# Reordering the last pair of a two-layer graph block: kernel chain by batches, two kernels turned into one bank, last convolutions summed onto the attention's banks

## The edit

Only the last pair's part of each engine's program changes. Each step of the kernel chain (spreading the squares and norms, scaling, factors) is done for batch 0 and then batch 1. The two kernels are no longer mixed on VectorE: ScalarE scales each, and TensorE transposes both into one bank, the second accumulating on the first. The four attention products of the pair before go together, ahead of the Gram products. The last attention's results stay in their banks, and the last convolutions accumulate on them; GpSimd has put `x + bias` into the other input buffer, and one addition makes the output. Two chunks of the pair before are copied out of PSUM by ScalarE and added by GpSimd. The stores are issued in another order.

The core of the diff:

```diff
+        ATTEND_LAST = [(flat(gram[1][1]), ("y_lin", GP, LAST, 2)), (ring_bank("v_lo", 1), ("v_lo", C, LAST, 2)),
+                       (flat(rows), ("kl_sum", C, LAST, NC)), (flat(gram[0][0]), ("kT_lo", GP, LAST, 1))]
+        CONVOLVE_BEFORE = [(flat(gram[0][1]), ("kl_sum", C, LAST, C)), (ring_bank("v_lo", 2), ("v_lo", C, LAST, 3)),
+                           (ring_bank("v_lo", 3), ("v_lo", C, LAST, 4)), (flat(gram[1][0]), ("kT_lo", GP, LAST, 2))]
+        last_sq = [rows[:, 0, :], gram[0][1][:, 0, :]]
+        last_rn = [rows[:, 0, :], gram[0][1][:, 1, :]]
+        x_last, out_last = x_in[LAST % 2], x_in[1 - LAST % 2]
+        h_last, h1s_last = q_sb, [y[a][:, 0] for a in range(2)]
...
+                def store_last(made, n, q, c, src):
+                    sp.wait_ge(S[made], n)
+                    sp.dma_start(out_pairs[q][:, c, :], src[:, c, :]).then_inc(S[f"st_out_{c}"], 16)
+                store(before, 0)
+                store(before, 1)
+                store_last("late_out", 1, before, 2, x1)
+                store_last("last_out", 1, LAST, 0, out_last)
+                store_last("late_out", 2, before, 3, x1)
+                for c in (1, 2, 3):
+                    store_last("last_out", c + 1, LAST, c, out_last)
...
+            def spread_squares_last(b):
+                if b == 0:
+                    after(pe, "kl_sum", C, LAST - 1, C)
+                else:
+                    after(pe, "kl_mask", GP, LAST, 1)
+                    after(pe, "y_lin", GP, LAST, 1)
+                after(pe, "dg_g", C, LAST, NC * (b + 1))
+                spread(sq, "mm_bcg", last_sq, (b,))
+            def spread_norms_last(b):
+                after(pe, "sqb", 1, LAST, b + 1)
+                after(pe, "rn_ready", 1, LAST, b + 1)
+                spread(rn, "mm_bcl", last_rn, (b,))
+            def turn_k_last(b):
+                after(pe, "kg_scaled", C, LAST, NC * (b + 1))
+                after(pe, "kl_scaled", C, 0, NC * (b + 1))
+                for m in range(NC):
+                    for k in range(NC):
+                        dst = k_turned[b][:, m, k * P:(k + 1) * P]
+                        pe.transpose(dst, kg[b][:, k, m * P:(m + 1) * P], ident[:])
+                        mm = pe.matmul(dst, kl[b][:, k, m * P:(m + 1) * P], ident[:], is_transpose=True, start=False, stop=True,
+                                       skip_group_check=True)
+                mm.then_inc(S["mm_kt"], 1)
...
             def attend(p, js=range(C)):
                 for j in js:
                     b, k = divmod(j, NC)
-                    dst = free_bank("x1_ready", j, p)
+                    if is_last(p - 1):
+                        dst, read = ATTEND_LAST[j]
+                        after(pe, *read)
+                    else:
+                        dst = bank("x1_ready", j, p)
                     after(pe, "kT_lo", GP, p - 1, b + 1)
...
             def convolve(p, j, passes):
                 b, m = divmod(j, NC)
-                dst = free_bank("out_ready", j, p)
+                if is_last(p):
+                    dst, read = CONVOLVE_BEFORE[j]
+                    after(pe, *read)
+                else:
+                    dst = bank("out_ready", j, p)
                 after(pe, "h1_lo", C, p - 1, NC * (b + 1))
                 product(dst, lambda a, t: adj2[a][:, t, m * P:(m + 1) * P], lambda a, t: h1s[a][:, NC * b + t, :], NC, "mm_l", passes)
+            def convolve_last(j, passes):
+                b, m = divmod(j, NC)
+                after(pe, "x1_ready", C, LAST, j + 1)
+                for a, made in ((0, "h1_hi"), (1, "h1_lo")):
+                    after(pe, made, C, LAST, NC * (b + 1))
+                    for w, of in passes:
+                        if of == a:
+                            for t in range(NC):
+                                mm = pe.matmul(ATTEND_LAST[j][0], adj2[w][:, t, m * P:(m + 1) * P], h1s_last[a][:, NC * b + t, :],
+                                               start=False, stop=True, skip_group_check=True)
+                mm.then_inc(S["mm_l"], 1)
...
             def last_pair(passes):
+                before = LAST
                 project_y(LAST, L)
                 project_y(LAST, G, (0, 1, 2))
                 turn_k(LAST - 1)
                 project_y(LAST, G, (3,))
-                attend(LAST, (0,))
+                attend(before)
                 gram_products(LAST, 0)
-                attend(LAST, (1,))
-                gram_products(LAST, 1)
+                gram_products(LAST, 1, (0,))
                 mirror(LAST, 0)
-                attend(LAST, (2,))
+                gram_products(LAST, 1, (1,))
+                spread_squares_last(0)
                 mirror(LAST, 1)
-                attend(LAST, (3,))
                 project_v(LAST, (0,), False)
-                spread_squares(LAST)
+                spread_norms_last(0)
+                spread_squares_last(1)
                 project_v(LAST, (1,), False)
-                spread_norms(LAST)
-                project_v(LAST, (2, 3), False)
-                turn_k(LAST)
-                convolve(LAST, 0, passes)
+                spread_norms_last(1)
+                turn_k_last(0)
+                project_v(LAST, (2,), False)
                 attend(PAIRS, (0, 1))
-                convolve(LAST, 1, passes)
+                project_v(LAST, (3,), False)
+                turn_k_last(1)
+                convolve(before, 0, passes)
                 attend(PAIRS, (2, 3))
-                convolve(LAST, 2, passes)
-                convolve(LAST, 3, passes)
+                for j in (1, 2, 3):
+                    convolve(before, j, passes)
                 for j in range(C):
-                    convolve(PAIRS, j, passes)
+                    convolve_last(j, passes)
...
+            def scale_l_last(b):
+                after(act, "col_l", 4, LAST, 4 * (b + 1))
+                for k in range(NC):
+                    c = NC * b + k
+                    act.activation(kl[b][:, k, :], kl[b][:, k, :], ACT.Copy, scale=fac_l[:, c:c + 1]).then_inc(S["kl_scaled"], 1)
+            def stage_before(c):
+                after(act, "mm_l", C, LAST - 1, c + 1)
+                act.activation(h[:, c, :], CONVOLVE_BEFORE[c][0], ACT.Copy).then_inc(S["out_staged"], 1)
...
             def last_pair():
+                v_hi = lambda j: split_hi(LAST, "mm_v", "v_lo", v[0], "v_hi", (j,))
                 kernel_and_y(LAST)
-                copy_q(LAST, range(C))
-                split_hi(LAST, "mm_v", "v_lo", v[0], "v_hi", (0,))
-                copy_sq_rows(LAST)
-                for b in range(GP):
-                    clamp_distance(LAST, b)
-                    gauss(LAST, b)
-                split_hi(LAST, "mm_v", "v_lo", v[0], "v_hi", (1,))
-                normalise_h1(LAST - 1, (0,))
+                copy_q(LAST, (0,))
+                normalise_h1(LAST - 1, (0, 1))
+                copy_q(LAST, (1,))
+                normalise_h1(LAST - 1, (2, 3))
+                copy_q(LAST, (2, 3))
+                copy_sq_last(0)
+                clamp_distance(LAST, 0)
+                gauss(LAST, 0)
+                v_hi(0)
+                copy_sq_last(1)
                 scale_g(LAST, 0)
-                split_hi(LAST, "mm_v", "v_lo", v[0], "v_hi", (2,))
+                clamp_distance(LAST, 1)
+                gauss(LAST, 1)
+                scale_l_last(0)
+                v_hi(1)
+                kernel_hi(LAST, (0,))
+                v_hi(2)
                 scale_g(LAST, 1)
-                normalise_h1(LAST - 1, (1,))
-                split_hi(LAST, "mm_v", "v_lo", v[0], "v_hi", (3,))
-                kernel_hi(LAST)
-                normalise_h1(LAST - 1, (2, 3))
-                for b in range(GP):
-                    normalise_h1(LAST, (NC * b, NC * b + 1), half=b)
+                scale_l_last(1)
+                v_hi(3)
+                kernel_hi(LAST, (1,))
+                normalise_h1_last(0)
+                stage_before(2)
+                stage_before(3)
+                normalise_h1_last(1)
...
+            def sum_cosine_last(b):
+                after(dve, "mm_bcl", 1, LAST, b + 1)
+                after(dve, "kl_mask", GP, LAST, b + 1)
+                for k in range(NC):
+                    c = NC * b + k
+                    dve.tensor_tensor_reduce(kl[b][:, k, :], kl[b][:, k, :], last_rn[b], 1.0, 0.0,
+                                             ALU.mult, ALU.add, sum_l[:, c:c + 1]).then_inc(S["kl_sum"], 1)
+            def factor_l_last(b):
+                at, n = slice(NC * b, NC * b + NC), 4 * b
+                after(dve, "kl_sum", C, LAST, NC * (b + 1))
...
+            def finish_last(c):
+                after(dve, "mm_l", C, LAST, c + 1)
+                dve.tensor_tensor(out_last[:, c, :], out_last[:, c, :], ATTEND_LAST[c][0], ALU.add).then_inc(S["last_out"], 1)
...
-                residual(before, (0, 1))
+                residual(before)
```

(170 more changed lines are left out.)

## The computation

```python
def L0(h):                                   # W_lang, W_grav, W_V, W_O; mask = adj
    z_l, z_g, v = h @ W_lang.T, h @ W_grav.T, h @ W_V.T
    zn  = z_l / max(norm(z_l), EPS)
    A_l = max(zn @ zn.T, 0) * not_eye
    d2  = max(sq + sq.T - 2 * z_g @ z_g.T, 0)         # sq = row sums of z_g ** 2
    A_g = exp(-d2 / (2 * sigma * sigma)) * not_eye
    K   = w_l * rows_to_one(A_l * adj) + (1 - w_l) * rows_to_one(A_g * adj)
    return (K @ v) @ W_O.T
x = x + L0(relu(layernorm(x)))
h = relu(layernorm(x))
x = x + adj_squared_entries.T @ h + bias              # einsum('bnf,nm->bmf', h, adj * adj) + bias
```

## The kernel as it stood

| what | before |
| --- | --- |
| median of 3 runs | 842.01 us (840.85 to 842.07) |
| the profiled execution's own time | 842.85 us |
| its span | 840.9 us |
| TensorE busy (matmul) | 817.9 us, 97% of the span |
| VectorE busy | 614.6 us, 73% |
| ScalarE busy | 391.5 us, 47% |
| GpSimd busy | 252.3 us, 30% |
| mean granted clock of TensorE | 0.989 |

### Its profile

How to read it: one execution, slowest core, us unless ns; L and a number is a source line. 1 busy time by engine, 2 the same in 40 slices (tenths; PEclk the granted TensorE clock), 3 DMA queues, 4 the chain that set the end, 5 groups by cost and what they waited for, 6 DMA issues and landing times.

```text
span 840.9 us, 12613 instructions
## 1 busy us (share of the span) xinstructions
PE 817.9 (97%) x3970; PEld 675.7 (80%) x3970; DVE 614.6 (73%) x1684; ACT 391.5 (47%) x699; POOL 252.3 (30%) x290
## 2 busy tenths in 40 slices
PE   7999999999999999999999999999999999999974
PEld 6888888888888888888888888888888888888852
DVE  4755868677786868778786867778687777958467
ACT  3735354453536445344535544453644535364242
POOL 1001051333315142341415234231613433151124
PEclk9999999999999999999999999999999999999987
DMA  7101002020110202010030302002020301101002
GB/s 274 51 1 51 1 1 100 1 101 0 51 48 0 100 0 100 0 72 28 0 100 0 100 0 99 0 15 85 0 100 0 100 0 40 60 0 50 2 0 101
DMA packets 22323, 38.53 MB, mean 46 GB/s; under 512 B 2464, under 2 KB 4768, under 8 KB 22304
## 3 DMA queue, kind: packets, MB, share of 16 engines
q1 hardware_dynamic: 22304, 38.28, 13.3%
HBM read 21.50 MB, written 16.78 MB: 46 GB/s over the span
## 4 chain that ended last, share of the span: by engine, by line
PE 94%; DVE 3%; ACT 1%; issue 1%; DMA 1%; POOL 0%; DVEq 0%; POOLq 0%
PE ring L253 38%; PE gram L253 21%; PE ring L329 9%; PE gram L329 5%; PE gram L331 4%; PE ring L331 4%; PE gram L357 3%; PE gram L309 2%; PE gram L386 2%; PE rows L364 2%; PE gram L285 1%; PE ring L309 1%; DVE st L711 1%; DMA kernels<-in_w_lang_t 1%; PE ring L274 0%
## 5 line engine op out<-in xcount | busy, mean ns | idle before, releaser
L562 ACT ACTIVATE q_sb<-gram 128x512 f32<-128x512 f32 x64 | 38.0, 593 | 161.2 <-PE gram L253 161.2
L253 PE MATMUL ring<-w_vo_hi,hT_hi 128*128 128x512 f32 x256 | 105.2, 411 | 0.0
L253 PE MATMUL ring<-w_vo_half,hT_lo 128*128 128x512 f32 x256 | 100.6, 393 | 0.0
L689 DVE TENSOR_TENSOR v_lo<-ring,v_hi 128x512 fp32r<-128x512 f32 x64 | 44.1, 690 | 77.2 <-ACT v_hi L523 77.2
L253 PE MATMUL ring<-w_vo_lo,hT_hi 128*128 128x512 f32 x256 | 100.5, 393 | 0.0
L253 PE MATMUL gram<-y_hi,hT_hi 128*128 128x512 f32 x256 | 99.7, 389 | 0.0
L253 PE MATMUL gram<-y_hi,hT_lo 128*128 128x512 f32 x256 | 99.7, 389 | 0.0
L253 PE MATMUL gram<-y_lo,hT_hi 128*128 128x512 f32 x256 | 99.6, 389 | 0.0
L523 ACT ACTIVATE y_hi<-ring 128x512 fp32r<-128x512 f32 x86 | 50.9, 593 | 73.4 <-PE ring L331 62.7
L815 DVE SCALAR_TENSOR_TENSOR h1s_lo<-h,h1s_hi 128x512 fp32r<-128x512 f32 x64 | 45.3, 712 | 49.1 <-POOL h L199 48.7
L1019 POOL TENSOR_SCALAR c_ve<-mv 128x4 f32<-128x4 f32 (+1 forms) x17 | 4.5, 265 | 251.6 <-DVE mv L722 251.6
(11 more groups left out here) (177 smaller groups left out, 1935.0 us busy)
## 6 DMA issues: line engine op xcount, KB each, us to landing
x_in<-in_x SPq DMA_DIRECT2D x64, 256.0 KB, 2.9
out<-x SPq DMA_DIRECT2D x60, 256.0 KB, 2.0
kernels<-in_w_lang_t SPq DMA_DIRECT2D x2, 512.0 KB, 5.0
x<-in_w_grav_t SPq DMA_DIRECT2D x2, 512.0 KB, 6.9
x_in<-in_w_v SPq DMA_DIRECT2D x1, 1024.0 KB, 9.6
q_sb<-in_w_o_t SPq DMA_DIRECT2D x1, 1024.0 KB, 11.6
out<-x_in SPq DMA_DIRECT2D x4, 256.0 KB, 2.7
adj_raw<-in_adj SPq DMA_DIRECT2D x1, 256.0 KB, 7.4
```

The costliest lines, as they stand in the source:

```text
L253: mm = pe.matmul(dst, lhs(a, t), rhs(b, t), start=(t == 0 and (a, b) == passes[0]), stop=(t == terms - 1 and (a, b) == passes[-1]))
L562: act.activation(q_sb[:, c, :], GRAMS[c], ACT.Copy).then_inc(S["q_copied"], 1)
L689: dve.tensor_tensor(dst, src, f(hi), ALU.subtract).then_inc(S[done], 1)
```

## Forecast, written ahead of the run

Behind the last pair's first products the kernel was taken to wait on chains. From 842.0 us, 5.5 us came off up to the attention's end and 5.4 behind it: about 831 us, 825.5 to 837 in 8 of 10 cases.

## On the chip

The edit hardly moved the run time (-0.31%).

The changed kernel takes 839.08 us (median of 7 runs, 837.71 to 839.86) against 842.01 us before (7 runs, 839.59 to 843.37). The ratio is 0.9969, with a 95% interval of 0.9959 to 0.998: faster by 0.3%, where 831 us, 1.3%, was forecast. The profiled execution took 839.08 us, its span is 837.4 us.

The account below looks back on a forecast made before the run.

Parts of the forecast that it names:

- the last pair's attention: Last pair, TensorE: less idling and turns at full rate would end the attention near 815.5 us, 5.5 us gained.
- the tail: From the attention's end to the end of the span: 14.5 us counted after the change, 5.4 us less.
- Some 2 us of idling in place of 5.28: TensorE ahead of the first turn, the transposes of batch 0's kernels: some 2 us of waiting instead of 5.28.
- Turns at full rate: TensorE's transposes of the last pair's kernels: full rate expected, though each turn has twice the transposes.
- residual, statistics and aggregation: Behind the last attention: these layer norm steps were counted at 1.8 us together.
- root and shift: Layer norm behind the last attention: these two steps were counted at 2.0 us.
- two splits: Between layer norm and convolution at the end: two splitting steps, counted at 1.4 us.
- two convolutions: TensorE at the end, behind the splitting: counted at 3.75 us at the low rate shown.
- the 1.0 us set aside for collisions: End of the kernel: 1.0 us allowance, which had to cover 1.3 MB of stores still coming bunched.
- The store term: End of the kernel, behind the last addition: the store was counted at 3.0 us.
- The rival of the other side: ScalarE's and VectorE's interleaved orders delay both turns; low rate for 76 matmuls, some 15 us: 846 us; slower given 0.06.

## Review

### Why the prediction was wrong

The forecast was 831 us, in a range of 825.5 to 837; measured were 839.08, against 842.01 before. The direction was right, the size was not. In the profiled execution the last pair's attention ended 5.2 us later than forecast (820.7 against 815.5 us) and the tail behind it took 2.2 us longer (16.7 against 14.5).

**The main cause.** The change put 7.8 us of GpSimd additions (the bias onto two chunks of the pair before, and `x + bias` for the last pair) between 794.2 and 802.0 us, on top of batch 0's kernel chain on VectorE. VectorE's instructions there with both inputs in SBUF, and the small column steps with a scalar, took longer beside them: two mask sums 1.27 and 1.49 us in place of 0.42, three column steps 1.10, 0.98 and 0.64 in place of 0.17, 0.23 and 0.15. With these additions alone moved to other places the kernel took 834.92 us, 4.2 less, all five steps were back at their short times, and TensorE's wait ahead of the first turn (the transposes of batch 0's kernels) went from 6.01 to 2.40 us. The Trainium skill has this in "SBUF — State Buffer", section "Who interferes with whom": VectorE and GpSimd share one pair of SBUF ports, held for a whole instruction, and "A DVE instruction with two SBUF inputs contends with a GpSimd instruction that reads SBUF". This case's trace agrees: the reduction with one input in PSUM took 0.42 us beside the additions, the one with both in SBUF 1.27 and 1.49. That the column steps grew too, 1.10 us for one with a single tensor as input, rests on the trace and the run with the additions moved.

**"Some 2 us of idling in place of 5.28", ahead of the first turn: this step failed.** The forecast gave no sum for it and put at nothing what GpSimd's added work costs VectorE; the wait was 6.01 us. In the kernel before, GpSimd had been idle for 9.82 us in that stretch, so durations read there did not hold after the change. With the additions moved the wait was 2.40 us, so the forecast of the chain itself was near.

**"Turns at full rate": failed for the first turn, behind that wait; the second turn ran at full rate.** Behind the 6.01 us of idling the clock was 0.50, the 1.2 GHz level. The first turn and the value product behind it took 5.65 us (804.23 to 809.88), and 3.83 us with the additions moved and the clock at 1.00: 1.8 us. Wait and rate together, 3.6 + 1.8 us, less 0.3 us by which TensorE came to the wait later in that run, are the 5.1 us by which the attention ended sooner there (815.56 us against 820.68). Full rate was not certain even with the wait that was forecast: with the bias additions moved, and GpSimd's late additions (two chunks of the pair before, in the tail) given to VectorE, the wait was again 2.40 us, and the first turn ran at the low rate, the clock at 0.57 on the mean of the 4 us around it.

**The tail, 14.5 us forecast, 16.7 measured.** From the attention's end to the end of the span: residual, statistics and aggregation 1.8 us as forecast; root and shift 2.45 for 2.0; two splits 2.5 for 1.4, held up by GpSimd's late additions; two convolutions 2.9 for 3.75; from the end of the last addition to the end of the span 5.3 us where 3.0 had been read from the kernel before. The two terms that were mis-sized most, splits and stores, came out 3.4 us longer, and the 1.0 us set aside for collisions did not cover them. Taking the late additions off GpSimd shortened the splits to 1.44 us and brought the last addition 1.26 us forward, but the time was 839.3 us: the stores, bunched at 375 GB/s with the DMA engines full, ended 5.9 us behind it and took the gain. The store term is also the one that varies: with the same instructions at the end it was 5.3 us in the changed kernel, 3.7 with the bias additions moved, and 6.1 with these moved and batch 0 scaled ahead of batch 1's steps. What sets it within these bounds no run shows.

**The rival of the other side** (the interleaved orders of ScalarE and VectorE hold up both turns, the low rate lasts for all the remaining matmuls, 846 us) came true in part, and for another reason: one turn was held up, by GpSimd's additions more than by the order (3.6 us against 1.6), and the rate was low only until 808 us, then 1.00 up to the tail.

**What else the kernel could have had.** With the bias additions moved, batch 0 scaled ahead of batch 1's steps, and the late additions on VectorE, it took 831.3 us. That this is the number forecast is luck: the first wait was 0.8 us there and not 2, by an order that the forecast did not have, and the tail took 15.2 us. Of these edits the order gave nothing that showed alone (838.91 us) and 2.6 us between medians of four runs once GpSimd was out of the way (834.92 to 832.31); it shortened the wait from 2.4 to 0.8 us, and the lowest runs of the two kernels are alike (831.82 and 831.84). Not tried: the stores spread over a longer stretch.

### What to carry to other kernels

When a change moves work to an idle engine, look at what the other engines do in that very stretch, and with which operands: durations read where GpSimd was idle did not hold beside it, and an instruction on VectorE with both inputs in SBUF grew from 0.42 to 1.27 us and more. Put such additions where VectorE reads PSUM, or where nothing waits for it: moved to 770 us, the four additions of `x + bias` took 5.03 us while VectorE's subtractions, which read PSUM there, took their usual 0.69 us. An edit tried alone can look worthless (838.91 us for the new order) until the wait ahead of it is gone, so test pairs before dropping it. And do not take one fast execution for the kernel: the one of 831.82 us, with the bias additions moved, had both the full rate and stores that ended 3.7 us behind the last addition, where the profiles of the other edits show 4.8 to 6.1, and the median of its four runs was 834.92.

### What the runs showed of the hardware

The same idle time of TensorE, 2.40 us, was followed by full rate in one execution, with transposes 0.11 us apart and the clock at 1.00, and by the low rate in another of nearly the same kernel, 0.21 us apart and 0.57 on the mean of the window. How often the low rate follows, no run counts. Behind 0.8 us of idling the clock was 1.00 in both executions that were profiled.

The stalled VectorE steps ran on until about the end of a GpSimd addition, whatever their own size: 1.27 and 1.49 us for sums that take 0.42, 1.10 and 0.98 us for column steps that take 0.17 and 0.23, beside additions of 1.3 us each (5.31 us for four). An estimate from that row, four equal additions from 796.68 us on, has them end at 798.0, 799.3, 800.7 and 802.0 us; the second sum and the three column steps ended at 798.43, 799.58, 800.79 and 802.01. The reciprocal among them took 0.17 us, and two steps with an input in PSUM, 0.74 us, as long as without the additions (0.75).
